# The opening of an AdaLN attention and sparse-FFN kernel, reordered: modulation as rows, query weights in quarters

## What was changed

SA and CA are computed as rows: 4 columns of `silu_c` are the stationary side and 512 columns of `wmod` stream, giving 4 x 512, which DVE copies to SBUF and eight small transposes turn to columns. Before, 32 small products for each block gave the columns directly. Eight matmuls of constants stand at the head of PE's stream. `wq` is loaded earlier, and is split in quarters: POOL copies the high part, DVE subtracts for the low part, and each query block waits for its own quarter. The bank tables and the gated memories are made later on DVE, between the `h1_low` and `sigma` steps; the sum of the norms on PE comes behind the first query block, and the conversion of the memories on ACT behind two of the `sigma` steps. The load of GB waits for the SA row, not for both blocks. The channels of `wmod` and `cT` lie on partitions in another order, the same for both.

```diff
@@ -42,6 +42,7 @@
...
 X_RING = 3
+WARM = 8
 SA, CA, GA, SB, CB, GB = range(6)
@@ -99,6 +100,7 @@
...
             banks_r = [banks_r0, sba("banks_r1", [P, K, NB, P])]
+            wq_raw = banks_r0[:].rearrange("p a b c -> p a (b c)")
             combT_hi = [sba(f"combT_hi{i}", [P, K, P], F32R) for i in range(2)]
@@ -124,6 +126,7 @@
...
             mod_rows = gate_sign
+            first_rows = gates
             ln_raw = sba("ln_raw", [P, 2, S, 6])
...
@@ -241,8 +245,8 @@
...
             with nc.allow_non_contiguous_dma(reason="16-byte rows of small tables"):
-                sp.dma_start(cT_sb[:], cT.rearrange("(k p) b -> p k b", p=P)).then_inc(small_in, 16)
-                wmod_k = wmod.rearrange("(k p) (i n) -> p i k n", p=P, n=D)
+                sp.dma_start(cT_sb[:], cT.rearrange("(p k) b -> p k b", k=K)).then_inc(small_in, 16)
+                wmod_k = wmod.rearrange("(p k) (i n) -> p i k n", k=K, n=D)
@@ -250,15 +254,14 @@
...
                 load_mod(CA, wmod_sb[:, 1])
+                sp.dma_start(wq_raw, wqT.rearrange("(k p) n -> p k n", p=P)).then_inc(wq_in, 16)
+                sp.dma_start(bank_sb[:], bank_w.partition_broadcast(P)).then_inc(norm_in, 16)
                 sp.dma_start(norm_raw[:], norm_hd.rearrange("(k p) n -> p k n", p=P)).then_inc(norm_in, 16)
                 sp.dma_start(mem_raw[:], mem_hd.rearrange("(k p) n e -> p k n e", p=P)).then_inc(norm_in, 16)
-                sp.dma_start(bank_sb[:], bank_w.partition_broadcast(P)).then_inc(norm_in, 16)
-                sp.dma_start(banks_r[0][:].rearrange("p a b c -> p a (b c)"),
-                             wqT.rearrange("(k p) n -> p k n", p=P)).then_inc(wq_in, 16)
                 load_mod(GA, x_ring[:, place(2)])
...
                 sp.dma_start(x_ring[:, place(1)], x_t[1]).then_inc(x_in[place(1)], 16)
-                sp.wait_ge(mods_mm, 1)
+                sp.wait_ge(rows_mm, 1)
                 load_mod(GB, wmod_sb[:, 0])
@@ -423,9 +426,13 @@
...
+            pool.wait_ge(wq_in, 16)
+            for g in range(K):
+                cols = slice(g * P, (g + 1) * P)
+                nc.gpsimd.tensor_copy(wq_hi[:, :, cols], wq_raw[:, :, cols]).then_inc(wq_hi_ready, 1)
             sigma_low(0, first=True)
-            pool.wait_ge(wa_hi, 3)
+            pool.wait_ge(wo_hi_ready, 1)
             nc.gpsimd.tensor_tensor(wo_lo[:], h2_full[:], wo_hi[:].bitcast(F32), ALU.subtract).then_inc(wa_lo, 1)
@@ -508,10 +515,12 @@
...
                 full(0)
+                if first:
+                    hi(0)
                 full(1)
...
                     act.wait_ge(q_done, 4 * t)
-                hi(0)
+                    hi(0)
                 hi(1)
@@ -542,13 +551,14 @@
...
-            def sigma_all(t, first=False, between=lambda: None):
+            def sigma_all(t, first=False, between=lambda: None, before_high=lambda: None):
                 sigma_exp(t, 0, first)
...
                 sigma_high(t, 1)
+                before_high()
                 sigma_exp(t, 3)
@@ -563,18 +573,18 @@
...
             normalize(0, 0, xn1, xn1_done)
-            act.wait_ge(wq_in, 16)
-            nc.scalar.activation(wq_hi[:], banks_r[0][:].rearrange("p a b c -> p a (b c)"),
-                                 ACT.Copy).then_inc(wa_hi, 1)
+            act.wait_ge(mods_ready, 1)
+            h1_split(0, first=True)
             act.wait_ge(bank_shifted, 1)
             nc.scalar.activation(bank_sb[:], bank_sb[:], ACT.Exp).then_inc(bank_exp, 1)
-            act.wait_ge(mods_ready, 1)
-            h1_split(0, first=True)
-            act.wait_ge(mem_bd_ready, 1)
-            nc.scalar.activation(mem_hi[:], xn2[:, :, 0:NB * HALF], ACT.Copy).then_inc(wa_hi, 1)
-            sigma_all(0, first=True)
+
+            def memories_high():
+                act.wait_ge(mem_bd_ready, 1)
+                nc.scalar.activation(mem_hi[:], xn2[:, :, 0:NB * HALF], ACT.Copy).then_inc(mem_hi_ready, 1)
+
+            sigma_all(0, first=True, before_high=memories_high)
             act.wait_ge(wo_in, 16)
-            nc.scalar.activation(wo_hi[:], h2_full[:], ACT.Copy).then_inc(wa_hi, 1)
+            nc.scalar.activation(wo_hi[:], h2_full[:], ACT.Copy).then_inc(wo_hi_ready, 1)
@@ -583,7 +593,7 @@
...
                 act.wait_ge(gates_ready, 1)
-                act.wait_ge(rows_mm, i + 1)
+                act.wait_ge(rows_mm, i + 3)
                 nc.scalar.activation(mod_rows[:, i], bank[7][0:B, :], ACT.Copy).then_inc(rows_done, 1)
@@ -797,12 +807,29 @@
...
             ln_scalars(0, 0)
+            for i in range(2):
+                dve.wait_ge(rows_mm, i + 1)
+                nc.vector.tensor_copy(first_rows[:, i], bank[4 + i][0:B, :]).then_inc(rows_done, 1)
+
+            def wq_low(g):
+                cols = slice(g * P, (g + 1) * P)
+                dve.wait_ge(wq_hi_ready, g + 1)
+                nc.vector.tensor_tensor(wq_lo[:, :, cols], wq_raw[:, :, cols], wq_hi[:, :, cols].bitcast(F32),
+                                        ALU.subtract).then_inc(wq_lo_ready, 1)
+
+            wq_low(0)
+            dve.wait_ge(mods_mm, 1)
+            mm, mm2 = (bank[i][:, 0:2 * K * B].rearrange("p (i k b) -> p i k b", i=2, k=K) for i in (3, 6))
+            nc.vector.tensor_copy(mods[:, 0], mm[:, 0])
+            nc.vector.tensor_scalar(mods[:, 1], mm[:, 1], 1.0, None, ALU.add).then_inc(mods_ready, 1)
+
             dve.wait_ge(norm_in, 48)
-
             link(nc.vector.tensor_reduce(bank_red[:], bank_sb[:], AX_X, ALU.max))
...
                                     ALU.subtract).then_inc(bank_shifted, 1)
-
+            h1_low(0, 0)
+            wq_low(1)
+            h1_low(0, 1)
@@ -815,21 +842,18 @@
...
                 rows = slice(DH * hh, DH * hh + DH)
-                nc.vector.tensor_copy(norm_cols[rows, :, hh // PAIR, :, hh % PAIR], norm_raw[rows])
+                ins = nc.vector.tensor_copy(norm_cols[rows, :, hh // PAIR, :, hh % PAIR], norm_raw[rows])
+            ins.then_inc(norm_bd_ready, 1)
+            h1_low(0, 2)
+            wq_low(2)
+            h1_low(0, 3)
+            wq_low(3)
...
                                          bank_red[:].unsqueeze(2).broadcast_to([P, K * HG, NB]), ALU.mult))
-            dve.wait_ge(wa_hi, 1)
-            nc.vector.tensor_tensor(wq_lo[:], banks_r[0][:].rearrange("p a b c -> p a (b c)"),
-                                    wq_hi[:].bitcast(F32), ALU.subtract)
-
-            dve.wait_ge(mods_mm, 1)
-            mm, mm2 = (bank[i][:, 0:2 * K * B].rearrange("p (i k b) -> p i k b", i=2, k=K) for i in (7, 6))
-            nc.vector.tensor_copy(mods[:, 0], mm[:, 0])
-            nc.vector.tensor_scalar(mods[:, 1], mm[:, 1], 1.0, None, ALU.add).then_inc(mods_ready, 1)
             dve.wait_ge(active_mm, 1)
@@ -839,18 +863,20 @@
...
             link(ins)
+            sigma_of(0, 0)
             for k in range(K):
...
                                                   gated(rows, PAIR * k + pair, h), ALU.mult)
-                h1_low(0, k)
             ins.then_inc(mem_bd_ready, 1)
-            dve.wait_ge(wa_hi, 2)
-            nc.vector.tensor_tensor(mem_lo[:], xn2[:, :, 0:NB * HALF], mem_hi[:].bitcast(F32), ALU.subtract).then_inc(gate_ready, 1)
-            for g in range(K):
-                sigma_of(0, g)
+            sigma_of(0, 1)
+            sigma_of(0, 2)
+            dve.wait_ge(mem_hi_ready, 1)
+            nc.vector.tensor_tensor(mem_lo[:], xn2[:, :, 0:NB * HALF], mem_hi[:].bitcast(F32),
+                                    ALU.subtract).then_inc(gate_ready, 1)
+            sigma_of(0, 3)
@@ -1087,16 +1113,6 @@
...
-            def mod_scalars(i, block_):
-
-                pe.wait_ge(wmod_in[block_], 16)
-                for f in range(K):
-                    for k in range(K):
-                        at = (i * K + f) * B
-                        ins = nc.tensor.matmul(bank[7][:, at:at + B], wmod_sb[:, i, k, f * P:(f + 1) * P],
-                                               silu_c[:, k], start=(k == 0), stop=(k == K - 1))
-                return ins
-
             def mod_row(block_, staged, to):
@@ -1104,9 +1120,12 @@
...
+            pe.wait_ge(consts_ready, 1)
+            for i in range(WARM):
+                nc.tensor.matmul(bank[7][:, 0:P], ones[:], ones[:], start=True, stop=True)
             pe.wait_ge(silu_c_ready, 1)
-            mod_scalars(0, SA)
-            mod_scalars(1, CA).then_inc(mods_mm, 1)
+            mod_row(SA, wmod_sb[:, 0], bank[4]).then_inc(rows_mm, 1)
+            mod_row(CA, wmod_sb[:, 1], bank[5]).then_inc(rows_mm, 1)
@@ -1184,19 +1203,25 @@
...
-            pe.wait_ge(consts_ready, 1)
-            pe.wait_ge(norm_in, 48)
-            nc.tensor.matmul(bank[5][:, 0:K * NB], ones[:], norm_raw[:].rearrange("p k n -> p (k n)"),
-                             start=True, stop=True).then_inc(active_mm, 1)
+            def row_columns(src, to):
+                for i in range(2):
+                    for f in range(K):
+                        at = (i * K + f) * B
```

(34 more changed lines are left out.)

## The program it belongs to

```python
mod = (silu(c) @ wmod).reshape(B, 6, 1, -1)          # B=4, c is (4, 512), wmod (512, 3072)
sa, ca, ga, sb, cb, gb = (mod[:, i] for i in range(6))
ga = (2 * (ga >= 0) - 1) * maximum(abs(ga), 0.25)     # gb alike
h = layernorm(x) * (1 + ca) + sa                      # x is (4, 1024, 512)
q = h @ Wq.T                                          # 16 heads of 32
sigma_q = elu(q) + 1
a = einsum('bhsd,nhde->nbhse', sigma_q, memories) / clip(einsum('bhsd,nhd->nbhs', sigma_q, memory_norms), EPS)
a = a * (memory_norms.sum(axis=(1, 2)) >= EPS)        # per bank n
combined = einsum('nbhse,hn->bhse', a, softmax(bank_weights))
x = x + ga * (combined @ Wo.T)
h = layernorm(x) * (1 + cb) + sb
hid = silu(h @ w_gate) * (h @ w_up)                   # 2048 wide
x = x + gb * (keep_two_of_four(hid) @ w_down)         # two largest magnitudes of each four
```

## Baseline

| what | value |
|---|---|
| time, median of 3 | 1446.71 us (1446.37 to 1449.19) |
| the profiled execution | 1446.95 us, span 1445.1 us |
| busy over the span: PE, DVE, ACT, POOL | 1400.0, 876.9, 509.6, 544.2 us |
| chain that ended last, share of PE | 79% |
| PE's first work (block SA has landed) | at 6.60 us |
| first tile of x read by DVE | at 9.19 us |
| `wq` landed, conversion by ACT starts | at 16.42 us |
| first query matmul | at 26.56 us |
| memory products on DVE (L846), sixteen | 4.5 us busy |
| last query matmul of the first tile begins | at 42.71 us |
| first product with the norms table (`norms(0, 0)`) | at 49.99 us |

### Profiler output for the unedited kernel

One profiled execution on the slowest core, in us unless ns is written; L12 is line 12 of the kernel. 1 busy time (PEld: TensorE's weight loads), 2 busy tenths in 40 slices (PEclk: granted clock), 3 DMA queues, 4 the chain that ended last, 5 costly groups with the idle time before them and its releaser, 6 DMA issues.

```text
span 1445.1 us, 18902 instructions
## 1 busy us (share of the span) xinstructions
PE 1400.0 (97%) x6890; PEld 1151.9 (80%) x6890; DVE 876.9 (61%) x1255; ACT 509.6 (35%) x794; POOL 544.2 (38%) x363
## 2 busy tenths in 40 slices
PE   7999999998989999999999999999999999999997
PEld 6678888887768888888888887878888888888885
DVE  5577777877576546454555557484654555563644
ACT  4546666666631222122221233332212212222221
POOL 0656566666043333131322335462313133232311
PEclk9999999999999999999999999999999999999999
DMA  7302222203420202020110312230202111020102
GB/s 253 106 21 97 87 87 87 87 29 146 151 90 29 95 0 94 0 94 29 65 65 29 113 40 95 88 124 1 95 6 89 59 36 65 29 94 0 65 0 94
DMA packets 24040, 102.41 MB, mean 71 GB/s; under 512 B 3012, under 2 KB 3524, under 8 KB 14284
## 3 DMA queue, kind: packets, MB, share of 16 engines
q1 hardware_dynamic: 24012, 102.05, 19.0%
HBM read 68.47 MB, written 33.57 MB: 71 GB/s over the span
## 4 chain that ended last, share of the span: by engine, by line
PE 79%; DVE 12%; issue 4%; ACT 3%; DMA 1%; POOL 1%; SPq 0%; DVEq 0%; POOLq 0%; ACTq 0%
PE bank L1085 25%; PE bank L1087 25%; PE bank L1086 25%; DVE banks_r L910 2%; PE bank L1113 1%; DVE h_abs L1037 1%; PE bank L1163 1%; DVE combT_lo L879 1%; DVE one_each L1025 1%; PE bank L1104 1%; DVE x_ring L873 1%; PE bank L1173 1%; DVE pair_lo L1019 1%; DVE ln_raw L757 1%; DVE inv_norm L897 1%
## 5 line engine op out<-in xcount | busy, mean ns | idle before, releaser
L1000 DVE TENSOR_TENSOR h_act<-bank,silu_g 128x512 f32<-128x512 f32 x128 | 88.0, 690 | 408.5 <-PE bank L1087 387.8
L444 POOL TENSOR_TENSOR hs_lo<-h_abs,hs_hi 128x512 fp32r<-128x512 f32 x128 | 174.9, 1396 | 417.6 <-ACT hs_hi L661 417.6
L400 POOL TENSOR_TENSOR h_lo<-h_raw,h_hi 128x512 fp32r<-128x512 f32 x64 | 125.1, 1982 | 236.8 <-ACT h_hi L644 236.8
L1085 PE MATMUL bank<-h_hi,up_w_hi 128*128 128x512 f32 x512 | 201.3, 393 | 7.2 <-DVE h_act L1000 6.0
L1085 PE MATMUL bank<-h_hi,gate_w_hi 128*128 128x512 f32 x512 | 200.4, 391 | 5.8 <-ACT silu_g L667 3.0
L1085 PE MATMUL bank<-down_w_hi,hs_hi 128*128 128x512 f32 x512 | 199.8, 390 | 2.9 <-POOL hs_lo L444 2.9
L1086 PE MATMUL bank<-h_lo,up_w_hi 128*128 128x512 f32 x512 | 200.8, 392 | 0.0
L1087 PE MATMUL bank<-h_hi,up_w_lo 128*128 128x512 f32 x512 | 200.5, 392 | 0.0
L1087 PE MATMUL bank<-h_hi,gate_w_lo 128*128 128x512 f32 x512 | 199.6, 390 | 0.0
L1086 PE MATMUL bank<-down_w_lo,hs_hi 128*128 128x512 f32 x512 | 199.5, 390 | 0.0
L1087 PE MATMUL bank<-down_w_hi,hs_lo 128*128 128x512 f32 x512 | 199.5, 390 | 0.0
(11 more groups left out here) (130 smaller groups left out, 2408.0 us busy)
## 6 DMA issues: line engine op xcount, KB each, us to landing
h_raw<-h2T_scratch SPq DMA_DIRECT2D x16, 1024.0 KB, 4.8
x_ring<-in_x_dram SPq DMA_DIRECT2D x8, 1024.0 KB, 4.9
x_scratch<-x_ring SPq DMA_DIRECT2D x8, 1024.0 KB, 3.9
h2T_scratch<-h_full SPq DMA_DIRECT2D x8, 1024.0 KB, 3.9
over_x<-x_scratch SPq DMA_DIRECT2D x8, 1024.0 KB, 4.8
acc_scratch<-over_x SPq DMA_DIRECT2D x8, 1024.0 KB, 3.9
over_x<-acc_scratch SPq DMA_DIRECT2D x8, 1024.0 KB, 4.8
out_dram<-over_x SPq DMA_DIRECT2D x8, 1024.0 KB, 3.9
```

Source lines behind the costliest of these rows:

```text
L400: nc.gpsimd.tensor_tensor(h2_lo[:, k], h2_raw[:, k], h2_hi[:, k].bitcast(F32), ALU.subtract).then_inc(h2_lo_done, 1)
L444: nc.gpsimd.tensor_tensor(hs_lo[:, j], h_abs[:, j], hs_hi[:, j].bitcast(F32), ALU.subtract).then_inc(hs_lo_done, 1)
L1000: nc.vector.tensor_tensor(h_act[:, cc, j], bank[2 * (j % 2) + 1][:], silu_g[:, j % 2], ALU.mult).then_inc(h_done, 1)
L1085: nc.tensor.matmul(out_, stat[0], mov[0], start=start, stop=False)
```

## Expected

PE was taken as busy nearly everywhere after the opening, so a shorter opening shifts everything. Gains of 5.3 (`mods`), 2.3 (`h1`) and 1.0 us (query matmuls) sum to 8.6: 1446.7 - 8.6 = 1438.1 us, range 1434.5 to 1441.5.

## Timing with the edit

The kernel needs nearly the same time, 0.37% less.

| | before | after |
|---|---|---|
| time, median of 11 runs each | 1446.71 us | 1442.22 us (1440.7 to 1444.48) |
| ratio, 95% interval | | 0.9963 (0.9951 to 0.9976) |
| span of the profiled execution | 1445.1 us | 1440.4 us |
| first query matmul | 26.56 us | 20.88 us |
| first product with the norms table | 49.99 us | 41.03 us |

What follows compares the result with a forecast made beforehand.

Steps and rivals of the forecast that it cites:

- `mods` at 17.9 us: Opening: with SA and CA as rows, ending at 12.3 and 15.8 us, `mods` are written 5.3 us earlier.
- the low part of the last `h1` block 6.3 us behind it: First tile: last `h1_lo` ends 6.3 us after `mods` instead of 8.6, gaining 2.3 us more.
- The second term: The 2.3 us gained between `mods` and the last `h1_lo`, as the sixteen memory products no longer stand between.
- The strongest way to a slower kernel: Slow rows and POOL copies hold `mods` past 23.2 us, memory products delay sigmas 4.5 us: about 1450 us; slower 0.02.
- The moved tables cost nothing: Tables moved behind the first sigma end about when GB's row is due, so they add no time.
- The constant matmuls bring the fast clock level during the SA row: PE's opening: constant matmuls ahead bring fast level during SA; a row takes about 3.5 us fast, 7 us slow.
- 1.0 us for query matmuls at the fast level: Query matmuls that ran slow after 31.8 us could be fast, worth up to 2.3 us; 1.0 counted.
- Everything behind the opening shifts by the same amount: Whole kernel after the opening: a shorter opening shifts everything behind it, so the full 8.6 us reaches the end.

## Review

### Why the direction was right and the gain smaller than the forecast

The forecast was a gain of 8.6 us; the measured one is 4.5 us in the medians and 5.4 us by the ratio. The main cause of the gain is that `mods`, the shift and scale that every `h1` block waits for, come 5.3 us earlier (23.02 to 17.75 us), and two old steps had each held them: 13.8 us of column products on TensorE until 20.4 us, and on DVE the whole low half of `wq` (`wq_lo`), which stood ahead of `mods` in its stream until 23.0 us. DVE could begin `wq_lo` only at 20.7 us, as it had waited until 19.9 us for ACT's exponentials of the bank weights. For the full gain both had to go. With the rows in the old order `mods` stayed at 23.23 us and the kernel took 1446.59 us, a ratio of 0.9992 (0.9981 to 1.0004). With the new order and the old column products they came at 20.25 us and the kernel took 1444.97 us, 0.998 (0.997 to 0.999). With the rows and the new order they come at 17.75 us and it takes 1442.22 us, 0.9963 (0.9951 to 0.9976).

The account of the whole gain needs profiles with the same clock in the opening. A second profile of each kernel has that: the query matmuls run at the fast steps in both. In the table `h1_lo` is the low part of the normalized input, the norms product is TensorE's first with the norms table, `inv_norm` is DVE's first step on its result, and an `x_ring` step is where DVE adds the attention output to x.

| step | before | after | ahead by |
|---|---|---|---|
| last `h1_lo` of the first tile ends | 31.72 | 23.95 | 7.8 |
| first norms product starts | 47.81 | 40.52 | 7.3 |
| first `inv_norm` starts | 51.08 | 45.69 | 5.4 |
| first `x_ring` step | 69.5 | 64.8 | 4.7 |
| last `x_ring` step | 373.7 | 368.8 | 4.9 |
| end of the span | 1446.7 | 1442.0 | 4.7 |

Point by point, with what the prediction said:

- **`mods` at 17.9 us, and the low part of the last `h1` block 6.3 us behind it, since the memory products no longer stand between.** Right: 17.75 us, and 24.46 us for the end of that block (24.2 forecast). Together the two terms were put at 7.6 us; the pairs of profiles give 7.3 and 7.8 us. The second term belongs to the order: from the start of the last `mods` step to the end of that block it took 7.1 us with the new order and the old column products, and 8.8 us with the rows in the old order.
- **The strongest way to a slower kernel** (slow rows, slow quarter copies on POOL, delayed sigmas) did not come about. The four quarters took POOL 3.07 us, and the second row ended at 16.1 us.
- **The moved tables cost nothing.** Nearly right. The sixteen memory products hold DVE for 5.72 us between the first and the second sigma. In the first profile the low part of the memories is done at 37.46 us, and the first gate row ends at 37.43 us, so the second one, which waits for it, starts at 37.51 us. In the second profiles the stretch from the last `h1_lo` to the norms product grew by 0.5 us (16.09 to 16.57 us). About half of that lies between the starts of the two gate rows (3.43 us before, 3.69 us after).
- **The constant matmuls bring the fast clock level during the SA row.** The level came during that row, but it came without them too, so this step failed, harmlessly. With them left out the two rows ended at 16.3 us and `mods` came at 17.93 us instead of 17.75 us; 1442.96 us, 0.9971 (0.996 to 0.9983). With them the SA row had ended at 11.87 us, and TensorE waited for the landing of block CA until 12.53 us: what they saved on the first row went into that wait.
- **1.0 us for query matmuls at the fast level.** No run shows that this term belongs to the change. The unchanged kernel ran its query matmuls at steps of 0.43 us until 36.3 us in one profile and at 0.23 us in the next, with its norms product at 49.99 and 47.81 us. What looked like a property of the kernel before was one execution's. All four profiles with the rows and the new order had the fast steps from the start, so whether the change makes slow steps rarer stays open.
- **Everything behind the opening shifts by the same amount.** This is the step that cost most. It missed a step that the earlier opening made longer: DVE's last step of the gates (it scales and signs them, and `inv_norm` stands behind it on DVE), 1.84 us before and 3.72 us after. It ended 1.1 us after POOL's 4.53 us step `wo_lo` (the low half of Wo) in both kernels; the earlier start only put it deeper into that step. With `wo_lo` held until the gates were ready it took 1.21 us, and `inv_norm` started at 43.36 us instead of 46.20 us. The loss is 1.9 us of the gain (7.3 to 5.4). With `wo_lo` held the last `x_ring` step came at 366.3 us, against 368.0 and 368.8 us, but the whole kernel took 1441.9 us, against 1442.22 and 1442.71 us, a difference that the runs do not resolve. So the loss is shown up to the end of the attention phase, and not in the time. The Trainium skill, page "SBUF — State Buffer", section "Who interferes with whom", says that a DVE operation with both inputs in SBUF contends with GpSimd's reads and that the one that comes second blocks until the first has ended. The trace agrees: of the 3.72 us, 2.65 lie before the end of POOL's step and 1.07 behind it.
- **Further 0.7 us** go between `inv_norm` and the first `x_ring` step (5.4 to 4.7). The granted clock over 50 to 100 us was 0.97 in the kernel before and 0.93 after, in the second profiles. That the lower clock is the cause was not tried, and the loss may not be the change's: this stretch took 17.6 and 18.5 us in the two profiles of the kernel before, 17.8 and 19.1 us in those of the changed one, so that in the first pair only 0.15 us went here.

So 7.8 - 0.5 - 1.9 - 0.7 = 4.7 us, the difference of the spans in the second pair of profiles; that of the medians is 4.5 us. In the first pair the kernel before lost 2.2 us to slow query matmuls and had its FFN phase 3.1 us shorter than the second time; the two work against each other, and hide the account.

### What to carry to other kernels

When an opening is shortened, list every stream that stands ahead of the value that all wait for: the removal of one holder gains nothing while another one holds the value longer. Then look at each step of DVE with two SBUF inputs behind it, and ask which POOL step it will meet once it starts earlier. Before a term of a sum is booked to a change, see whether a second execution of the unchanged kernel has it already.

### What the runs showed of the hardware

- The clock level of the opening differs between executions of one program: query matmuls of the unchanged kernel at steps of 0.43 us until 36.3 us in one profile, and at 0.23 us from 26.5 us in the other, 2.2 us at the norms product. These are the 1.2 and 2.4 GHz levels. The profile's clock column read 1.00 in both up to 50 us, so in the first stretch the steps must be read, not the column.
- Pauses of TensorE are followed by a granted clock of 0.5 for some microseconds in some executions and not in others. Behind the pauses near 943 and 1426 us the kernel before had no drop in its first profile and both in its second (the mean over 10 us 1.00 and 0.83), though the pause near 1426 us was 2.2 us long in both; its FFN phase was 3.1 us longer. The Trainium skill, page "TensorE: Matmul & The Clock Gate", section "What's actually happening", says that the default state is throttled and that activity releases the throttle; the slow first steps of the SA row and the drops behind pauses agree. The slow query matmuls of the kernel before agree less well: they came in one of two profiles, and in both TensorE had run the 13.8 us of column products shortly before. The two profiles are of one program, so which pause is hit was not set by the kernel here.
- POOL does not only slow DVE, it holds it: in the changed kernel one memory product took 1.28 us instead of 0.28 us (from 30.56 to 31.84 us) while POOL's `sigma_lo` ran from 30.37 to 31.70 us.
